# A recommendation tower on eight cores: plain fp32 products for the 64-row stages, and the remaining fields summed on VectorE

### Which function is being tuned?

```python
e = stack([tbl_f[ids[:, f]] for f in range(8)], axis=1)          # 512 x 8 x 1024
x_not = e[:, not_idx]                                            # 2 fields
t = tanh(relu(x_not @ Wn1 + bn1) @ Wn2 + bn2)                    # N1, N2
iv = e.at[:, not_idx].set(t)
and_out = relu(concat(pair a, pair b) @ Wa1 + ba1) @ Wa2 + ba2   # A1, A2: 2 pairs of fields of iv
or_out  = relu(concat(pair a, pair b) @ Wo1 + bo1) @ Wo2 + bo2   # O1, O2: 1 pair
z = (and_out.sum(1) + or_out.sum(1) + (fields of iv in no pair).sum(1)) / count
h = relu(concat(z, dense_ctx) @ W_top1 + b_top1)                 # T1
y = relu(h @ W_top2 + b_top2) @ W_top3
```

### Which lines change?

Stages O1, A2, O2 and T1 are no longer split: each of their weight tiles is multiplied by one plain fp32 product straight from the chunk's slot, with 64 columns of x; even tiles write partitions 0 to 63 of the accumulator and odd tiles 64 to 127. The remaining fields are summed by nine VectorE operations in place of TensorE products. The row numbers of the NOT fields are worked out first, and their gather goes out ahead of the others; only chunk 1 waits for an issued gather. The biases of N1 and N2 are added after four pieces rather than before the first. There are seven slots for chunks, and the extra fp32r split of the last inputs (aux) is gone. Warming products are 52 and 3, from 70 and 10.

```diff
-RAW_SLOTS, W_SLOTS = 6, 6
+RAW_SLOTS, W_SLOTS = 7, 6
+SPLIT_PIECES = START[3]
-GATHERS_BEFORE = {2: 2, 3: 4}
+GATHERS_BEFORE = {1: 1}
-WARMING, WARMING_LATE = 70, 10
+WARMING, WARMING_LATE = 52, 3
...
 # sync
-                if c >= RAW_SLOTS:
+                if c >= RAW_SLOTS and 2 * (c - RAW_SLOTS) < SPLIT_PIECES:
                     sp.wait_ge(w_lo, 2 * (c - RAW_SLOTS) + 2)
+                elif c >= RAW_SLOTS:
+                    sp.wait_ge(piece_done, 2 * (c - RAW_SLOTS) + 2)
...
 # gpsimd
+            pool.wait_ge(not_row_ready, 1)
+            pool.indirect_dma_start(not_rows[:, :], None, table, bass.IndirectOffsetOnAxis(ap=not_at[:, :], axis=0))\
+                .then_inc(rows_in[0], 16)
+            nc.gpsimd.memset(issue_mark[:, :], 0.0).then_inc(gathers_issued, 1)
             pool.wait_ge(row_ready, 1)
-            for g in range(GROUPS):
+            for g in range(1, GROUPS):
...
 # scalar and vector, in the loop over pieces
-                split(n)
+                if n < SPLIT_PIECES:
+                    split(n)
...
 # vector
+            def add_rest():
+                dve.wait_ge(t_ready, 2)
+                dve.wait_ge(spare_kept, 2)
+                dve.wait_ge(pair_kept, 6)
+                link(V.tensor_scalar(not_rest[:, :, :], xt[:, 0], share[:, 0:1], None, ALU.mult))
+                for slot in range(1, SLOTS):
+                    ins = V.scalar_tensor_tensor(out=not_rest[:, :, :], in0=xt[:, slot], scalar=share[:, slot:slot + 1],
+                                                 in1=not_rest[:, :, :], op0=ALU.mult, op1=ALU.add)
...
 # tensor
+            def whole_products(n):
+                s, half, side, k0 = piece_place(n)
+                wait_operand(s, half, side, k0)
+                pe.wait_ge(*arrived(n))
                 tiles = 2 if s != T1 else 4
                 columns = 2 * HALF // tiles
                 for kk in range(tiles):
...
-                    for x_part, part in pairs:
-                        w = w_part[:, n % W_SLOTS, part].rearrange("p k n -> p (k n)")[:, columns * kk:columns * (kk + 1)]
-                        ins = nc.tensor.matmul(accumulator(s, half), x_part, w,
-                                               start=False, stop=False, skip_group_check=True)
+                    x = {O1: or_x[:, side, k, :], A2: and_sum[:, k // 4, k % 4, :], O2: or_h[:, k, :],
+                         T1: z[:, k // 4, k % 4, :]}[s]
+                    rows = slice(B * (k % 2), B * (k % 2) + B)
+                    w = raw_piece(n).rearrange("p k n -> p (k n)")[:, columns * kk:columns * (kk + 1)]
+                    ins = nc.tensor.matmul(accumulator(s, half)[rows], x, w, start=False, stop=False, skip_group_check=True)
                 ins.then_inc(piece_done, 1)
...
             pe.wait_ge(consts_in, 16)
-            pe.wait_ge(bias_picked, 1)
-            pe.wait_ge(bias_lo, 1)
-            add_bias(N1)
-            add_bias(N2)
             pe.wait_ge(rows_in[0], 16)
...
             for n in range(PIECES):
+                if n == END[N1, 0]:
+                    pe.wait_ge(bias_picked, 1)
+                    pe.wait_ge(bias_lo, 1)
+                    add_bias(N1)
+                    add_bias(N2)
...
-                if n in REST_AT:
-                    turn_rest(REST_AT.index(n))
```

More of the change, by code:

```diff
@@ L29 @@
 CHUNKS = PIECES // 2
-RAW_SLOTS, W_SLOTS = 6, 6
+RAW_SLOTS, W_SLOTS = 7, 6
+SPLIT_PIECES = START[3]
 LOADED_APART = tuple(range(CHUNKS - 3, CHUNKS))
-GATHERS_BEFORE = {2: 2, 3: 4}
+GATHERS_BEFORE = {1: 1}
 PAIR_TURN_AT, PAIR_KEEP_AT = (5, 9, 11), (10, 14, 17)
 SETUP_REST_AT = 19
[L41 to L46, removed]
+REST_AT = START[O1] + 2
+AUX_AT = 36
 EVACUATE = {(N1, 0): 5, (N1, 1): 3, (N2, 0): 6, (N2, 1): 5, (A1, 0): 6, (A1, 1): 6, (O1, 0): 4, (O1, 1): 4,
@@ L104, in tower @@
         and_x = sb("and_x", [P, 2, 2, KT, P], FP32R)
-        or_x = sb("or_x", [P, 2, KT, P], FP32R)
-        and_h, or_h, z_x = not_x[:, 0], not_x[:, 1], not_h[:, 0]
+        or_x = sb("or_x", [P, 2, KT, B])
+        or_h = sb("or_h", [P, KT, B])
         not_rows = sb("not_rows", [P, H])
@@ L118, in tower @@
         bias_pick = sb("bias_pick", [P, len(SELECTED), 2, B], FP32R)
-        aux_raw = xt[:, 3:5, :, :].rearrange("p s k b -> p (s k b)")[:, 0:D1 + P]
-        aux_x = sb("aux_x", [P, D1 + P], FP32R)
+        aux_x = sb("aux_x", [DENSE + 1, D1 + P])
         w2 = sb("w2", [P, D1 // P, D2])
@@ L127, in tower @@
         z = sb("z", [P, 2, 4, B])
-        rest_fold = sb("rest_fold", [P, GROUPS, B])
         h1 = sb("h1", [P, D1 // P, B])
@@ L131, in tower @@
         y = sb("y", [1, B])
-        issue_mark = sb("issue_mark", [P, GROUPS])
-        small = sb("small", [P, 400])
+        issue_mark = sb("issue_mark", [P, 1])
+        small = sb("small", [P, 480])
+        not_at = sb("not_at", [P, 1], INT32)
         row_at = sb("row_at", [P, GROUPS], INT32)
@@ L148, in tower @@
         in_pair, slot_f, rest, other_rest = keep(PAIR_SLOTS * F), keep(PAIR_SLOTS * F), keep(F), keep(F)
-        count, inv, twice, once, t_share, share_f = keep(1), keep(1), keep(1), keep(1), keep(2), keep(2 * F)
-        rest_f, rest_share = keep(GROUPS * F), keep(GROUPS)
+        count, inv, twice, apart, mine, mine_rows, not_f = keep(1), keep(1), keep(1), keep(1), keep(1), keep(F), keep(1)
+        place_f, fields_f, not_0, slot_back = keep(1), keep(F), keep(1), keep(F)
+        share_f, share = keep(SLOTS * F), keep(SLOTS)
         ints_in, consts_in, out_done = sem("ints_in"), sem("consts_in"), sem("out_done")
@@ L160, in tower @@
         bias_zeroed, gathers_issued = sem("bias_zeroed"), sem("gathers_issued")
-        row_ready, slot_ready, rest_ready, spare_kept = (
-            sem("row_ready"), sem("slot_ready"), sem("rest_ready"), sem("spare_kept"))
-        rest_added, rest_kept = sem("rest_added"), sem("rest_kept")
+        not_row_ready, row_ready, slot_ready, spare_kept = (
+            sem("not_row_ready"), sem("row_ready"), sem("slot_ready"), sem("spare_kept"))
+        rest_kept = sem("rest_kept")
         bias_hi, bias_lo, bias_picked = sem("bias_hi"), sem("bias_lo"), sem("bias_picked")
-        aux_hi, aux_lo = sem("aux_hi"), sem("aux_lo")
         w_hi, w_lo, piece_done = sem("w_hi"), sem("w_lo"), sem("piece_done")
@@ L172, in tower @@
         hidden_hi, hidden_lo = sem("hidden_hi"), sem("hidden_lo")
[L173 to L177, removed]
+        t_ready, and_hi, and_lo, or_ready = sem("t_ready"), sem("and_hi"), sem("and_lo"), sem("or_ready")
+        and_first, and_summed = sem("and_first"), sem("and_summed")
+        or_h_ready, z_ready = sem("or_h_ready"), sem("z_ready")
         h1_ready, top2_done, h2_ready_act, h2_ready_dve, y_done, y_ready = (
@@ L206, in arrived @@
             return raw_in[c % RAW_SLOTS], 16 * (c // RAW_SLOTS + 1)
-        def split_steps(n):
-            return (slice(0, 2),) if n < PIECES - 1 else (slice(0, 1), slice(1, 2))
         block = ctx.enter_context(nc.Block())
@@ L236, in _ @@
             nc.gpsimd.memset(bias_raw, 0.0).then_inc(bias_zeroed, 1)
+            pool.wait_ge(not_row_ready, 1)
+            pool.indirect_dma_start(not_rows[:, :], None, table, bass.IndirectOffsetOnAxis(ap=not_at[:, :], axis=0))\
+                .then_inc(rows_in[0], 16)
+            nc.gpsimd.memset(issue_mark[:, :], 0.0).then_inc(gathers_issued, 1)
             pool.wait_ge(row_ready, 1)
-            for g in range(GROUPS):
-                to = not_rows[:, :] if g == 0 else pair_rows[:, g - 1, :]
-                pool.indirect_dma_start(to, None, table, bass.IndirectOffsetOnAxis(ap=row_at[:, g:g + 1], axis=0))\
+            for g in range(1, GROUPS):
+                pool.indirect_dma_start(pair_rows[:, g - 1, :], None, table,
+                                        bass.IndirectOffsetOnAxis(ap=row_at[:, g:g + 1], axis=0))\
                     .then_inc(rows_in[g], 16)
-                nc.gpsimd.memset(issue_mark[:, g:g + 1], 0.0).then_inc(gathers_issued, 1)
-            pool.wait_ge(or_lo, 2)
-            nc.gpsimd.memset(aux_raw, 0.0).then_inc(aux_zeroed, 1)
+            nc.gpsimd.memset(aux_x[:, D1 + B:], 0.0).then_inc(aux_zeroed, 1)
         @block.scalar
         def _(act):
-            act.wait_ge(ints_in, 16)
+            act.wait_ge(warm_ready, 1)
             act.dma_start(cst[:, :], consts).then_inc(consts_in, 16)
@@ L261, in split @@
                     act.wait_ge(piece_done, n - W_SLOTS + 1)
-                for k in split_steps(n):
-                    nc.scalar.activation(w_part[:, n % W_SLOTS, 0, k], raw_piece(n)[:, k], ACT.Copy).then_inc(w_hi, 1)
+                nc.scalar.activation(w_part[:, n % W_SLOTS, 0], raw_piece(n), ACT.Copy).then_inc(w_hi, 1)
             def evacuate(s, half):
@@ L287, in or_operand @@
             def or_operand(side):
-                nc.scalar.activation(or_x[:, side, :, 0:B],
+                nc.scalar.activation(or_x[:, side, :, :],
                                      xt[:, bass.ds(slot_reg[4 + side], 1), :, :]
```

(143 more changed lines are left out.)

### What did one profiled run look like?

How to read it: one execution, slowest core, us unless ns; L and a number is a source line. 1 busy time by engine, 2 the same in 40 slices (tenths; PEclk the granted TensorE clock), 3 DMA queues, 4 the chain that set the end, 5 groups by cost and what they waited for, 6 DMA issues and landing times.

```text
span 138.6 us, 1756 instructions; the slowest of 8 cores (131.8 to 138.6 us)
## 1 busy us (share of the span) xinstructions
PE 128.1 (92%) x624; PEld 111.3 (80%) x624; DVE 99.5 (72%) x138; ACT 90.2 (65%) x119; POOL 6.2 (4%) x14
## 2 busy tenths in 40 slices
PE   6992089999999899999999999999999999998994
PEld 6992079888888688888888888898888888887992
DVE  3713276945389899999998759729973999976901
ACT  0350509935699995999776789078907969477430
POOL 3380000000000000001000000000000000000000
PEclk9999658988888888888888888888888888888887
DMA  5799999999999999999999999999999999500000
GB/s 48 227 313 289 306 331 359 328 336 324 352 355 314 341 348 312 331 341 343 312 336 326 338 354 339 342 331 353 342 341 326 314 287 393 215 4 0 0 5 0
DMA packets 6410, 38.65 MB, mean 279 GB/s; under 512 B 850, under 2 KB 978, under 8 KB 2434
## 3 DMA queue, kind: packets, MB, share of 16 engines
q1 hardware_dynamic: 5474, 35.67, 76.9%
q0 software_dynamic: 576, 2.10, 5.1%
q10 hardware_dynamic: 352, 0.77, 1.8%
HBM read 38.54 MB, written 0.00 MB: 278 GB/s over the span
## 4 chain that ended last, share of the span: by engine, by line
PE 79%; DMA 9%; ACT 6%; issue 1%; DVE 1%; ACTq 1%
PE PS L663 59%; DMA xt<-biases 8%; PE PS L601 6%; PE PS L558 4%; PE PS L589 4%; ACT w_part L263 3%; PE PS L574 3%; PE PS L722 2%; ACT xt L313 1%; DMA int_in<-ints 1%; PE PS L669 1%; DVE bias L495 1%; ACTq L255 1%; ACT out_rows L271 1%; ACT bias L296 1%
## 5 line engine op out<-in xcount | busy, mean ns | idle before, releaser
L435 DVE TENSOR_TENSOR w_part<-w_raw,w_part 128x1024 fp32r<-128x1024 f32 (+1 forms) x69 | 80.3, 1204 | 20.5 <-ACT w_part L263 20.4
L263 ACT ACTIVATE w_part<-w_raw 128x1024 fp32r<-128x1024 f32 (+1 forms) x69 | 68.9, 1040 | 7.9 <-DMA w_raw<-weights 4.3
L663 PE MATMUL PS<-w_part,not_x 128*128 128x512 f32 x112 | 29.9, 426 | 0.0
L663 PEld LDWEIGHTS PS<-w_part,not_x 128*128 128x128 f32 x112 | 23.2, 211 | 4.4
L663 PE MATMUL PS<-w_part,and_x 128*128 128x512 f32 x96 | 25.9, 435 | 0.0
L663 PEld LDWEIGHTS PS<-w_part,and_x 128*128 128x128 f32 x96 | 20.8, 218 | 4.1
L663 PE MATMUL PS<-w_part,or_x 128*128 128x512 f32 x64 | 18.9, 443 | 0.0
L663 PE MATMUL PS<-w_part,not_h 128*128 128x512 f32 (+1 forms) x80 | 18.5, 389 | 0.0
L271 ACT ACTIVATE out_rows<-PS 128x512 f32<-128x512 f32 (+1 forms) x12 | 6.8, 565 | 16.3 <-PE PS L663 16.3
L663 PEld LDWEIGHTS PS<-w_part,not_h 128*128 128x128 f32 x80 | 14.6, 219 | 1.8
L663 PEld LDWEIGHTS PS<-w_part,or_x 128*128 128x128 f32 x64 | 13.4, 219 | 2.2
(11 more groups left out here) (90 smaller groups left out, 69.7 us busy)
## 6 DMA issues: line engine op xcount, KB each, us to landing
w_raw<-weights SPq DMA_DIRECT2D x31, 1024.0 KB, 11.9
w_raw<-weights SPq DMA_DIRECT2D x6, 512.0 KB, 8.7
w<-w_top ACTq DMA_DIRECT2D x1, 512.0 KB, 24.7
cst<-consts ACTq DMA_DIRECT2D x1, 103.0 KB
xt<-aux ACTq DMA_DIRECT2D x2, 42.5 KB
xt<-biases ACTq DMA_DIRECT2D x2, 28.0 KB
pair_rows<-table,row_at POOLq DMA_INDIRECT x3, 17.7
int_in<-ints SPq DMA_DIRECT2D x1, 18.0 KB, 1.8
```

The source lines that it names most:

```text
L263: nc.scalar.activation(w_part[:, n % W_SLOTS, 0, k], raw_piece(n)[:, k], ACT.Copy).then_inc(w_hi, 1)
L435: V.tensor_tensor(w_part[:, n % W_SLOTS, 1, k], raw_piece(n)[:, k], w_part[:, n % W_SLOTS, 0, k].bitcast(FP32), ALU.subtract).then_inc(w_l ...
L663: ins = nc.tensor.matmul(accumulator(s, half), x_part, w, start=False, stop=False, skip_group_check=True)
```

### What were the times without the change?

| | |
|---|---|
| runs, us | 137.04, 140.68, 140.35 (median 140.35) |
| span of the profiled execution (core 1, the slowest) | 138.6 us |
| spans of all cores | 131.8 to 138.6 us |
| TensorE / VectorE / ScalarE busy, core 1 | 92% / 72% / 65% |
| granted clock, core 1 and core 4 | 0.825 and 0.974 |
| DMA, core 1 | 38.65 MB, mean 279 GB/s |

### What happened to the run time?

Run time went down by 3.3%.

| | before | after |
|---|---|---|
| median of the runs, us | 139.12 (137.04 to 140.68) | 133.21 (132.35 to 134.34) |
| ratio, 95% interval | | 0.967 (0.959 to 0.975) |
| profiled execution: spans of the cores, us | 131.8 to 138.6 | 129.1 to 132.5 |
| granted clock of the cores | 0.825 to 0.974 | 0.960 to 0.987 |
| VectorE / ScalarE busy, slowest core | 72% / 65% | 45% / 40% |

By that ratio the change is 3.3% faster; 127 us was forecast. In some runs pairs of neighbouring cores have a granted clock near 0.83 and the time is longer (cores 0 and 1, and 6 and 7, in the profiled execution of before); the ratio of 0.967 goes with 137.04 and 137.89 us for before, without its two longer runs, and leaves out the slowest run of after, its profiled one at 134.34 us.

A forecast was written before the change was run, and what follows sets the result against it. Bounds: the DMA stream on core 4, TensorE on slow-clock core 1. With all cores waiting for weights, 119 us, one 1 us piece and a 5.3 us tail gave 125.3 us; 1.7 us more made 127 us, range 123 to 143.

The forecast's parts named there:

- The overlap of the array's halves: Plain products on TensorE: odd and even tiles run side by side, so a 64-row piece stays near 1.05 us.
- TensorE as the bound of the slow cores: Core 1, clock 0.81: TensorE runs without a gap to 132.74 us; the change removes eight groups of 1.01 us.
- The start: First products no longer wait for the biases: expected near 10 us, from 17.45 us on core 4.
- The end of the stream: Weight transfers on core 4: the stream cannot end much before 119 us, with DMA engines full until about then.
- one piece of 1 us follows: After the last weights on core 4: a single piece of 1 us remains before the products end.
- The rest of the tail: From the last product to the span's end on core 4: the 5.3 us of before stay.
- One core for eight: Whole span: summed from core 4's stream and tail to 125.3 us, with all cores waiting for the weights.
- The 1.7 us: Added to the span: the median of the runs stood 1.7 us above the profiled span, giving 127 us.
- The other side: TensorE: halves do not overlap, 36 pieces of 1.05 us double, about 158 us at the lower clock; chance of slower 0.17.

The follow-up runs named there:

- the late start of before: Changed kernel with gathers after the full row numbers, chunks 2 and 3 held back, biases of N1 and N2 first, 70 and 10 warming products: 132.98 us, ratio 0.976.
- the early part alone: Kernel before with NOT rows gathered first, only chunk 1 held back, biases of N1 and N2 later, 52 and 3 warming products: 136.62 us, ratio 1.0045.
- the version with the shorter row behind O2: Changed kernel with aux products moved ahead of O2 and half of T1's products left out: 130.95 us, ratio 0.960 to before.

### Why the forecast of faster held and its size did not

**What made the kernel faster.** In the stages at the end, the weights and the operands no longer pass through ScalarE and VectorE to be split. With plain products in O2 and T1 alone, 12 of 68 pieces, the median went from 136.07 to 133.69 us, ratio 0.980 (0.967 to 0.993), against 0.967 (0.959 to 0.975) for the whole change. The trace shows the place: on core 4 before, VectorE was busy for 7.96 us of the stretch from 110 to 118 us and made seven low parts in a row; O2's last piece was there by 116.03 us and its low part at 118.77 us. On core 4 after, VectorE is busy for 0.48 us in that stretch, and O2's products end at 118.34 us instead of 120.28 us. The two windows, of before and of after (us, busy time of PE, PEld, DVE, ACT and POOL, clock, DMA share, GB/s):

```profile
110.00:118.00 8.00, 7.36 (x34) 5.17 (x33) 7.96 (x9) 6.51 (x7) 0.00 (x0) 1.00 0.93 298
110.00:118.00 8.00, 6.44 (x32) 2.50 (x32) 0.48 (x1) 0.60 (x1) 0.00 (x0) 1.00 0.98 292
```

A little over a percent between the two ratios is left, no more than the intervals are wide. The seventh slot does not hold it (0.965 with six) nor does the TensorE time of the remaining fields (0.967 with their products back); the early start may (0.976, interval 0.966 to 0.986, with the late start of before put back), and that stays open.

**The overlap of the array's halves: right.** The forecast took a plain fp32 product as twice the pair that it replaces, with even and odd tiles side by side, and no row showed that yet. On core 5 of after, seven pieces took 6.23 us, 0.89 us a piece; the row in the timeline is

```profile
74.59 6.23 PE L624 MATMUL PS<-w_raw,or_x 128*64 128x512 f32 x28
```

A plain product is two records, so the 28 records are 14 tiles, and they start every 0.22 us. On core 4 before, 16 split products of 512 columns took 3.66 us in a stretch of O1, 0.23 us each, and a 64-row piece has four such; the row is of that core's chain:

```profile
74.66 3.66 PE PS L663 x16
```

TensorE's time for a piece is thus the same in both forms. That this comes from the halves is seen beside the aux products of T1, plain fp32 too, but over all 128 columns of the array and 17 rows deep. On core 4 of after, both with 256 columns of weights:

```profile
118.27 1.12 PE L664 MATMUL PS<-aux_x 17*128 17x256 f32 x4
120.36 3.83 PE L624 MATMUL PS<-w_raw,z 128*64 128x256 f32 x32
```

The next work started 1.05 us after the first of the four aux records, 0.26 us a record; the 32 records of T1, in halves, came 0.12 us apart. There are only two aux products on a core, so this is a comparison and not a test of its own. The Trainium skill, TensorEngine Tiling (Array Packing), section Tiling Modes, has tiles of the array operate independently; the trace agrees, with 0.12 us between records in halves and 0.26 us without.

**TensorE as the bound of the slow cores: not where the gain came from.** The forecast read core 1, with TensorE busy without a gap at clock 0.81, as what the change would free, and counted its gain of 13 us from a median of 140.35 us. Before has that clock only now and then: beside the experiments it was there in two of 33 runs of before, and in the others no core had a mean below 0.89. The ratio of 0.967 goes with 137.04 and 137.89 us for before, so about 3 of the 13 us were not there to be gained. Taking the remaining fields' products off TensorE left the time where it was, ratio 1.000 (0.996 to 1.004), and putting them back into the changed kernel left 0.967. What they are worth to a core at clock 0.81 stays open, since no core of those runs stood there.

**The start: wrong in size, and worth nothing to the kernel before.** The first product was expected near 10 us. On the eight cores it came at 13.24 to 18.19 us, where it had come at 17.45 to 22.77 us; on core 4 it moved only from 17.45 to 17.27 us. The sum gave the start no term. For the kernel before that was right, as the early part alone gave 1.0045 (1.0005 to 1.0084); for the changed kernel it stays open, as said above.

**The end of the stream: too early.** "The stream cannot end much before 119 us" took the window with a DMA share of 0.08, from 119 to 122 us, as behind its end. A chunk is whole only with its last packet, and the stream of after ran on: on core 4 its share is 0.80 from 118 to 120 us, 0.36 from 120 to 122 us and 0.04 behind that. When 2.8 us of TensorE's work behind O2 was taken out, T1's last piece waited for its weights until 121.81 us on core 1.

**The step that failed: "one piece of 1 us follows".** The forecast let a single piece of T1 follow the last weights, so that T1 would end at 120 us. In the program all four pieces of T1 stand behind O2's last products on TensorE, and the aux products and a fold stand between. Two of the four need the second half of z, which needs O2's last products; the other two need only its first half, which was done at 116.20 us on core 4, and stand behind by the program's order. Whether their weights were there sooner, and what it would give to run them ahead, no run shows. From the end of O2's products core 4 has 1.06 us of aux products, 1.04 us of folding and 3.76 us of T1, so T1 ends at 124.19 us where the forecast had 120. The rest of the tail was right: 5.3 us were taken and 5.4 us measured, to 129.6 us. From O2's last product to the end it was 11.5 us before and is 11.3 us after: the change brought O2's end forward and shortened nothing behind it.

**One core for eight: 1 to 3 us too few.** The forecast used core 4, and the time goes by the slowest. On core 3 of after O2's last piece came at 120.19 us and the span is 132.5 us, against 129.6 us on core 4. The sum is 125.3 us forecast, plus 4.3 us of stream and tail, plus 2.9 us for the slowest core: 132.5 us. That is the longest of the four runs; in the other three the slowest core's span was 130.6 to 131.6 us, 0.9 to 1.4 us above core 4. The 1.7 us taken from the slowest core's span to the time of the run came out as 1.8 us.

**The other side**, 158 us if the halves did not overlap, did not come, since they overlap.

### What carries over to other kernels?

When a kernel waits for one stream of weights to its end, a change is worth what it takes out between the landing of the last pieces and the end; work taken off the busiest engine in the middle (the remaining fields' products here, ratio 1.000) or a start moved forward (1.0045) was worth nothing in the kernel before. To size that tail, follow the order of work from the last operand and not from the last byte: as the program stands, the last stage began only after the stage ahead of it had ended, so four pieces stood where one had been counted. And before a core is read as the bound, compare its granted clock with that of the others.

### What did the runs show of the hardware?

Plain fp32 products in two 64-column halves of the array kept the pace of the split form: a pair of tiles of 128 by 512 weights took 0.89 us, as four fp32r products over all 128 columns at 0.23 us do. Over all 128 columns, plain fp32 took 0.26 us a record at 256 columns of weights, against 0.12 us in halves.

The stream's last packets straggle. On core 4 after, the share is 0.80, 0.36 and 0.04 in three windows of 2 us, after more than 100 us at about 1.0.

A short wait late in the stream can be followed by half the clock. With six slots, TensorE of core 0 waited 2.20 us for weights ahead of 112.22 us; its windows then show half the clock, the level of 1.2 GHz, in most of the stretch from 112 to 120 us:

```profile
108.00:112.00 4.00, 1.94 (x8) 0.57 (x8) 0.00 (x0) 0.60 (x1) 0.00 (x0) 1.00 0.99 283
112.00:116.00 4.00, 3.78 (x12) 2.08 (x12) 0.00 (x0) 0.00 (x0) 0.00 (x0) 0.52 1.05 396
116.00:120.00 4.00, 4.00 (x13) 1.15 (x12) 0.48 (x1) 0.00 (x0) 0.00 (x0) 0.62 0.55 192
```

Core 0 ended at 131.4 us in that run; core 4, at full clock throughout this stretch, ended at 127.9 us. It does not follow each time: core 3 of the version with the shorter row behind O2 waited 2.32 us ahead of 88.35 us and kept a clock of 1.00.
